# Adding the experts' rows into an internal HBM buffer and copying it to the output at the end

## The edit

An internal HBM tensor `combined` of 51 tiles of 128 rows takes the place of `out` in the last layer. All 50 tiles of X are stored to it, and tile 49 (the zeros) a second time into the 51st. The scatters add into `combined`, without a bounds check: padding rows land in the last two tiles. When all adds have landed, SyncE copies the first 6250 rows of `combined` to `out` by one DMA from HBM to HBM, laid out as 128 stretches of 50,000 bytes, and waits for it.

```diff
--- before.py
+++ after.py
@@ -100,6 +100,7 @@
         slot_map[f * SLOT_COLUMNS:(f + 1) * SLOT_COLUMNS, :].rearrange("k p -> (k p)")[0:SLOTS] for f in range(6))
     tile_of_rank_row = dram("tile_of_rank_row", (TP,), I32)
     expert_table = dram("expert_table", ((NT + 1) * P, D + NE))
+    combined = dram("combined", ((NT + 2) * P, D))
     expert_row = dram("expert_row", (P,), I32)
     by_node = lambda a: a[0:(NT - 1) * P, :].rearrange("(t p) d -> p t d", p=P)
 
@@ -1831,8 +1832,9 @@
                         one = expert_of(sp, m)
                         wait(sp, made, 2 * (m - 1))
                         sp.dma_start(w2[:, u, :], m_w2[one, :, :, :].rearrange("a p k n -> p (a k n)")).then_inc(w2_in[u], 16)
-                sp.dma_start(by_node(out), X[:, 0:NT - 1, :]).then_inc(kept, 16)
-                sp.dma_start(out[(NT - 1) * P:N, :], X[0:N - (NT - 1) * P, NT - 1, :]).then_inc(kept, 16)
+                homes = combined.rearrange("(t p) d -> p t d", p=P)
+                sp.dma_start(homes[:, 0:NT + 1, :], X[:]).then_inc(kept, 16)
+                sp.dma_start(homes[:, NT + 1:NT + 2, :], X[:, NT:NT + 1, :]).then_inc(kept, 16)
                 sp.dma_start(gain[:], m_g.rearrange("e p k -> p e k")).then_inc(params, 16)
                 sp.dma_start(shift[:], m_b.rearrange("e p k -> p e k")).then_inc(params, 16)
                 sp.dma_start(b1[:], m_b1.rearrange("e p k -> p e k")).then_inc(params, 16)
@@ -1847,6 +1849,9 @@
                 for u in range(2):
                     sp.wait_ge(added[u], 32 * pairs + 32 * PEELED)
                     sp.sem_inc(dma_open, 1)
+                flat = lambda of: of.rearrange("n d -> (n d)").rearrange("(p f) -> p f", p=P)
+                sp.dma_start(flat(out), flat(combined[0:N, :])).then_inc(finished, 16)
+                sp.wait_ge(finished, 16)
 
             @block.gpsimd
             def _(pool):
@@ -1857,8 +1862,8 @@
                     pool.wait_ge(homes_ready, m + 1)
                     pool.sem_inc(dma_open, 1)
                     for j in range(2):
-                        pool.indirect_dma_start(out, bass.IndirectOffsetOnAxis(ap=homes[:, u, j:j + 1].bitcast(U32), axis=0),
-                                                y[:, u, j, :], None, bounds_check=N - 1, oob_is_err=False, compute_op=ALU.add).then_inc(added[u], 16)
+                        pool.indirect_dma_start(combined, bass.IndirectOffsetOnAxis(ap=homes[:, u, j:j + 1].bitcast(U32), axis=0),
+                                                y[:, u, j, :], None, compute_op=ALU.add).then_inc(added[u], 16)
 
                 def work(part):
                     if part(3):
```

## What the kernel has to compute

```python
def _L1_ffn_ref(x, Wr, br, ln_g, ln_b, W1, b1, W2, b2):
    xt = x.reshape(N, D)                       # N = 6250, D = 256
    probs = jax.nn.softmax(xt @ Wr + br, axis=-1)
    top_p, top_idx = jax.lax.top_k(probs, 2)
    weights = top_p / top_p.sum(axis=-1, keepdims=True)
    ...
    xe = xn[None, :, :] * ln_g[:, None, :] + ln_b[:, None, :]
    h = jax.nn.gelu(jnp.einsum('end,edh->enh', xe, W1) + b1[:, None, :], approximate=False)
    y = jnp.einsum('enh,ehd->end', h, W2) + b2[:, None, :]
    y_tok = jnp.transpose(y, (1, 0, 2))
    sel = jnp.take_along_axis(y_tok, top_idx[:, :, None], axis=1)
    out = (weights[:, :, None] * sel).sum(axis=1)
    return out.reshape(B, S, D)
...
x = x + _L1_ffn_ref(_layernorm(x, axis=-1)[None], ...)[0]
return x
```

## The kernel as it stood

| | |
|---|---|
| time, median of 3 | 3537.37 us (3536.91 to 3540.36) |
| the profiled execution: its own time, and its span | 3536.91 us, 3535.1 us |
| busy share of the span | PE 75%, DVE 74%, POOL 62%, ACT 29% |
| software DMA queue (indirect DMAs) | 99072 packets, 233.49 MB |
| hardware DMA queue | 65387 packets, 152.94 MB |
| X stored to `out` | issued at 2797.93 us |
| adding scatters of L1860 | 104, the first at 2900.3 us, the last at 3526.77 us |

### One profiled run, no edit

The page is one execution under the profiler, slowest core; times in us unless marked ns, Lnnn a source line. Parts: engine busy times, 40 slices in busy tenths (PEclk is TensorE's granted clock), DMA queues, the critical chain, the costliest instruction groups (busy, mean ns, idle before and its releaser), DMA issues. The chain is left out here.

```text
span 3535.1 us, 55789 instructions
## 1 busy us (share of the span) xinstructions
PE 2639.2 (75%) x15311; PEld 2236.0 (63%) x15311; DVE 2619.7 (74%) x6603; ACT 1007.9 (29%) x2073; POOL 2179.5 (62%) x2147
## 2 busy tenths in 40 slices
PE   6888466666666665899956776777677569999997
PEld 4777354444444444789945555555555369999997
DVE  6999566666666666969967777777777778888886
ACT  0021000000000002545501111111111268888886
POOL 0455577777777774345567777777777235555554
PEclk9999677788788777999978888888888789999999
DMA  3011433333333332001133333333333447777775
GB/s 98 10 43 33 121 105 106 105 105 105 105 106 105 106 105 66 1 3 37 45 99 113 111 112 113 112 112 112 111 113 112 130 145 209 214 213 210 209 213 131
DMA packets 164679, 389.01 MB, mean 110 GB/s; under 512 B 46378, under 2 KB 95602, under 8 KB 151019
## 3 DMA queue, kind: packets, MB, share of 16 engines
q0 software_dynamic: 99072, 233.49, 24.5%
q1 hardware_dynamic: 65387, 152.94, 13.3%
HBM read 343.97 MB, written 42.98 MB: 109 GB/s over the span
## 5 line engine op out<-in xcount | busy, mean ns | idle before, releaser
L1081 POOL DMA_INDIRECT g_got<-table,e_source x1568 | 1492.0, 952 | 505.9 <-issue 458.2
L1174 PE MATMUL psum<-g_got,g_route 128*128 x3328 | 1082.0, 483 | 649.5 <-DMA g_got<-table,e_source 266.0
L1174 PEld LDWEIGHTS psum<-g_got,g_route 128*128 128x128 f32 x3328 | 760.4, 239 | 892.0 <-issue 766.9
L1107 DVE TENSOR_TENSOR A<-A,psum 128x256 f32 x1664 | 698.8, 420 | 525.7 <-PE psum L1174 347.4
L1090 DVE TENSOR_SCALAR g_route<-columns,e_local,e_weight 128x128 f32<-128x128 f32 x1664 | 471.1, 362 | 17.5 <-issue 12.5
L368 POOL DMA_INDIRECT records<-rec,place x120 | 149.6, 1247 | 220.4 <-ACT rec L580 122.2
L142 PE MATMUL psum<-e_xt_hi,e_w_hi 128*128 128x256 f32 x832 | 238.9, 287 | 34.3 <-DVE e_w_lo L1973 25.8
L1582 POOL TENSOR_TENSOR f_ht_lo<-f_ht,f_ht_hi 128x512 fp32r<-128x512 f32 x100 | 133.9, 1343 | 185.7 <-ACT f_ht_hi L1531 180.2
L142 PE MATMUL psum<-e_w_hi,e_ht_hi 128*128 128x256 f32 x832 | 237.5, 285 | 3.1 <-DVE e_w_lo L1981 3.1
L1860 POOL DMA_INDIRECT out<-e_y,e_homes x104 | 198.9, 1913 | 63.4 <-POOL e_homes L1856 47.6
L144 PE MATMUL psum<-e_xt_hi,e_w_lo 128*128 128x256 f32 x832 | 233.6, 281 | 0.0
(11 more groups left out here) (420 smaller groups left out, 5147.7 us busy)
## 6 DMA issues: line engine op xcount, KB each, us to landing
e_w<-in_m_w SPq DMA_DIRECT2D x104, 1024.0 KB, 5.3
g_got<-table,e_source POOLq DMA_INDIRECT x1568, 2.8
expert_table<-g_normal SPq DMA_DIRECT2D x52, 128.0 KB
table<-xn SPq DMA_DIRECT2D x49, 128.0 KB, 1.7
X<-in_x SPq DMA_DIRECT2D x1, 6144.0 KB
table<-f_ring SPq DMA_DIRECT2D x24, 256.0 KB, 2.1
out<-X SPq DMA_DIRECT2D x1, 6144.0 KB
f_w<-in_f_w SPq DMA_DIRECT2D x2, 1024.0 KB, 6.8
```

Source lines behind the costliest of these rows:

```text
L1081: pool.indirect_dma_start(got[:, c % RING, :], None, rows, bass.IndirectOffsetOnAxis(ap=source[:, c:c + 1].bitcast(U32), axis=0)).then_inc ...
L1107: dve.tensor_tensor(to, to, sums_of(c), ALU.add).then_inc(added, 1)
L1174: ins = pe.matmul(sums_of(c), route[:, c % (GB + GSEM), :], row(got, at[j % GSEM]), start=True, stop=True)
```

## Timing with the edit

Run time went up by 0.57%.

The changed kernel takes 3558.99 us (3557.14 to 3561.04, four runs) against 3537.73 us for the kernel before (3536.91 to 3540.36, the three runs of its page and one more), ratio 1.0057 with a 95% interval of 1.0041 to 1.0074: it is slower by 21 us, between 14.5 and 26.2 us. The profiled execution took 3561.4 us, its span is 3559.6 us.

What follows compares the result with a forecast made beforehand. The last stage was taken as paced by POOL's waits for ScalarE's scaled rows, with only its end moving: 24 (copy's bytes) + 3 (issue and landing) - 1 (shorter scatters) = +26 us, 3563 us; range 3552 to 3584.

Steps and rivals of the forecast that it cites:

- The copy lies behind everything and sets the end: End of last stage: a 6.40 MB HBM-to-HBM copy must follow the last scatter, with all engines idle and nothing to hide behind.
- 24 us for the copy's bytes and 3 us for issue and landing: Final copy: 18.4 us at 348 GB/s to 26.7 us at 240 GB/s; issue and landing add about 3 us, estimated.
- The forecast's slow case: Final copy: if reading and writing in HBM share what the load of X reaches, it takes some 36 us.
- Only a closing of the kernel follows the last scatter's landing, and the copy adds to it in full: Kernel's end: after the last scatter only 6.8 us for landing and closing follow; the copy now has to follow, unhidden.
- A scatter without its bounds check could be shorter, some 1 us back at the end: Scatters on POOL: 0.7 us saved each mostly becomes waiting; only the last one or two count, about 1 us back.
- Nothing changes in between: Middle of last stage: POOL waits 164.5 us for ScalarE's rows, so shorter scatters gain nothing; rival, 73 us back: 2 in 100.
- 0.4 for the first alone: Start of last stage: the first store is 6.55 MB instead of 6.40 MB, 0.4 us more, with no change there.

## Review

### Why the prediction was right, and which of its terms were off

The prediction was 3563 us, slower by 26 us, in a range of 3552 to 3584; 3558.99 us was measured, 21 us slower. The main cause is the copy of 6.40 MB from HBM to HBM at the kernel's end, with nothing beside it but a DRAIN of GpSimd that closed the kernel before as well. With the copy alone added to the kernel before, the time rose by 15.5 us (interval 13.5 to 22.3); with everything else of the change kept and the copy cut to 384 rows, it was 3537.67 against 3539.61 us, no difference.

- **The copy lies behind everything and sets the end: right.** It can't start before the last add has landed, and no engine computes while it runs. In the profiles the tail, from the last scatter's start to the end of the span, grew from 8.3 to 26.7 us.
- **24 us for the copy's bytes and 3 us for issue and landing: right in kind, 4.6 us too large.** It took 22.4 us. Copies of 384, 3125 and 6250 rows landed in 3.5, 12.2 and 22.4 us: 318 GB/s and about 2.3 us fixed, so 20.1 us for the bytes. The 3 us were rounded up: the 1 MB weight load behind them lands in 5.3 us, 3.0 of them its bytes, which leaves 2.3. The 24 us had no working of their own; they stood between 18.4 us, by the store of X at 348 GB/s, and 26.7 us, by its load at 240 GB/s. The row that the load's rate was to come from shows 262 GB/s, for 20 to 30 us. Two stretches of the kernel before show more (busy us of TensorE's matmuls and weight loads, VectorE, ScalarE and GpSimd, then granted clock, DMA share, GB/s):

```profile
10.00:16.00 6.00, 0.00 (x0) 0.00 (x0) 5.19 (x16) 0.00 (x0) 0.00 (x0) 1.00 1.10 240
18.00:26.00 8.00, 8.00 (x86) 8.00 (x86) 8.00 (x30) 0.00 (x0) 0.00 (x0) 1.00 1.10 348
```

  So the load too went at 348 GB/s later on, in the same pieces of 1 KB. In its slow part larger pieces, of loads issued before it, ran beside it (210 of 1434 packets above 2 KB from 6 to 14 us, 1 of 2718 from 18 to 26 us); that they slowed it is not shown. Its low rate was no guide for a copy that runs alone, and not for pieces of 1 KB: the copy in such pieces took 22.0 us. The forecast's slow case, some 36 us if reads and writes share a rate, is 12.8 MB at the store's 348 GB/s (36.8 us) and not at the load's 240, as it said (53 us); the measured 22.4 us lie under both. The Trainium skill, DMA: Bandwidth & Descriptors, section "Anatomy of one DMA — SWDGE (gpsimd) path", puts the fixed cost of one DMA at about 2.0 us on GpSimd's path; this copy went out from SyncE, and its 2.3 us come near that.
- **Only a closing of the kernel follows the last scatter's landing, and the copy adds to it in full: the step that failed.** The forecast kept the 6.8 us for landing and closing that it saw in the kernel before and put the copy's time on top. But GpSimd's DRAIN at the end of the block lasts 9.6 us from 3525.2 us on and outlives the landed adds; SyncE had been ready 5.5 us before the end. With the copy in place the DRAIN runs beside it, and only 0.5 us follow the landing. So 5.0 us came back. With the copy cut to 384 rows, which landed 3.5 us after its issue, within the DRAIN, the tail stayed at 8.3 us and the time didn't rise. The row of this DRAIN was in the trace of before; the chain of waits there ended with it.
- **A scatter without its bounds check could be shorter, some 1 us back at the end: wrong in sign, small.** On POOL it took 1.97 us on the mean against 1.91; over six traces it was 1.96 to 1.97 us in the four kernels without the check and 1.91 and 1.93 us in the two with it. And the padding rows, 139 of the last 256, had been dropped by the check and are now moved: 0.26 MB in place of 0.12 MB for the last two scatters, and 3.87 instead of 2.8 us until SyncE can go on, 1.0 us more. Whether the check as such costs anything wasn't separated from the padding rows.
- **Nothing changes in between: right.** The first and the last scatter are 625 us apart against 626.5, and POOL still waits mostly for ScalarE's rows (166.2 us against 164.5). The two stores of X grew from 6.40 to 6.68 MB together, 0.8 us at 348 GB/s where the forecast had 0.4 for the first alone; neither shows: with everything new but a copy of 384 rows, the last scatter came 728.3 us after the store's issue, against 728.8 us before.

The sum with the measured terms: 22.4 for the copy, + 1.0 for the later landing, - 5.0 for the closing that it runs beside = 18.4 us. The medians say 21 us, with an interval of 14.5 to 26.2 us, which holds it. The 3 us between them are not shown to be the change's: in the profiled executions the changed kernel was already 4.6 us late where its first changed instruction is issued, and its median stands against only four runs of the kernel before. Against 19 runs of it, median 3539.61 us, the changed kernel with its copy in rows of 1 KB took 18.7 us more, with a tail 18.0 us longer. The tail's 18.4 us lie 7.6 us under the forecast's 26: 4.6 of the copy and 5.0 of the closing, less 2.0 of the scatter's end, where the error went the other way. That the time came nearer, 21 against 26 us, is in part luck.

### What to carry to other kernels

A last DMA behind the last computation costs its bytes at the rate that such a transfer reaches alone, here 22.4 us for 6.40 MB, and it is better to accumulate into the output itself, as long as nothing else needs the buffer. Before that cost is added to the time, look for what closes the kernel now: if one engine's closing outlasts the data, as GpSimd's DRAIN did here, the first microseconds are free, 5.0 us in this kernel. And a bounds check that drops rows also drops their bytes, which counts for the last DMA of a chain.

### What the runs showed of the hardware beyond that

- GpSimd's DRAIN at the end of the last block lasted 9.63 to 9.72 us in all six traces, whatever SyncE did meanwhile. That length is no constant: at the ends of the two graph convolutions' blocks in the kernel before it lasted 21.6 us. What stays the same is its end, 6.5 to 6.6 us after GpSimd's last indirect DMA instruction had ended (3528.32 to 3534.8 us in the last block, 1369.2 to 1375.8 and 2769.2 to 2775.7 us in the other two); the DRAIN only starts earlier where more of these instructions are still to run (12 gathers at 2754.1 us, one scatter at 3525.2). It doesn't follow the landing either: its end came 5.2 us after the adds had landed before, 4.2 us after in the changed kernel. What it waits for, no run shows. The drains of the other engines at that place lasted 7 ns (SyncE) to 2.3 us (TensorE).

```profile
L1010 POOLq DRAIN  x2: 21556/21596/21636, 1354.2 to 2754.1; - x2
...
2768.20 0.95 POOL L1081 DMA_INDIRECT g_got<-table,e_source  x1 [0.30 <-issue]
```

- The copy from HBM to HBM landed 22.4 us after its issue for 6.40 MB, the changed kernel's store of X from SBUF 20.5 us for 6.55 MB: 286 against 320 GB/s, the fixed part included.
- A row that the bounds check of an indirect DMA drops still counts as a packet (288 for the last two scatters with the check and without), but a small one: 171 of them were under 512 bytes against 32.
- The layout of the copy made no difference to its time: 128 stretches of 50,000 bytes took 22.4 us, rows of 1 KB 22.0 us. Only SyncE's issue changed, from 0.63 us to 15.9 us.
